# Scaled keys and residual sums on VectorE instead of GpSimd, with new orders on four engines

## What was changed

Sixteen instructions move from GpSimd to VectorE: for each of the four tiles the normalised keys, gk, xk and rs. The lists of TensorE, VectorE and ScalarE and the order of PSUM jobs (PLAN) are written anew; GpSimd keeps its small power chains. The operations and their shapes stay the same. On VectorE the wait ahead of xk is for the read of PSUM job "logs" in place of dec_ready. Of the new orders only the last tiles are shown.

```diff
@@ GpSimd
-            a_scale(2)
-            sums(2)
-            scaled(1, tail, xk, xk_ready, dec_ready)
-            keys(2)
-            scaled(2, bp, gk, gk_ready, bp_ready)
-            scaled(2, tail, xk, xk_ready, dec_ready)
-            a_scale(3)
-            sums(3)
-            keys(3)
-            scaled(3, bp, gk, gk_ready, bp_ready)
-            scaled(3, tail, xk, xk_ready, dec_ready)
+            a_scale(2)
+            a_scale(3)
@@ VectorE, new functions
+            def sums(m):
+                dve.wait_ge(xa_ready, B * (m + 1))
+                dve.wait_ge(st_res, 16 * (m + 1))
+                V.tensor_tensor(rs[:], acc[:], xa[:], ALU.add).then_inc(res_ready, 1)
+            def keys_scaled(m):
+                dve.wait_ge(kv_ready, B * (m + 1))
+                dve.wait_ge(ninv_ready, m + 1)
+                V.tensor_tensor(kn.rearrange("p b (h d) -> p b h d", d=HD), kv[:, :, 0:DI].rearrange("p b (h d) -> p b h d", d=HD),
+                                        ninv[:, 0].rearrange("p (b h) -> p b h", b=B).unsqueeze(3).broadcast_to([P, B, H, HD]),
+                                        ALU.mult).then_inc(kn_ready, 1)
+            def scaled(m, by, dst, rdy, wait):
+                dve.wait_ge(kn_ready, m + 1)
+                dve.wait_ge(wait, m + 1)
+                V.tensor_tensor(dst[:, :, 0], kn.rearrange("p b (h d) -> p b h d", d=HD),
+                                        by[:].rearrange("p (b h) -> p b h", b=B).unsqueeze(3).broadcast_to([P, B, H, HD]),
+                                        ALU.mult).then_inc(rdy, 1)
@@ VectorE, the list from the last attention head on
             att_head(3)
-            out_turn(1)
-            att_back(2)
             att_band(2)
-            att_norm(3)
             att_solve(2)
+            att_norm(3)
             segment(2, 0)
             segment(2, 1)
             segment(2, 2)
-            out_back(1)
             segment(2, 3)
             segment(2, 4)
             segment(2, 5)
+            sums(3)
+            att_norms(3)
+            att_skip(3)
             segment(2, 6)
-            att_norms(3)
             att_rates(3)
             att_decay(3)
+            att_inverse(3)
+            keys_scaled(3)
+            att_loss(3)
+            out_back(1)
             segment(2, 7)
-            att_skip(3)
+            att_bands(3, 0)
             att_turn(3)
-            att_inverse(3)
-            att_loss(3)
+            scaled(3, bp, gk, gk_ready, bp_ready)
+            att_bands(3, 1)
             att_angle(3)
             att_read(2, 0)
-            att_bands(3, 0)
-            att_read(2, 1)
-            att_bands(3, 1)
             att_inputs(3)
             att_frame(3)
-            out_turn(2)
-            att_back(3)
+            att_read(2, 1)
+            scaled(3, tail, xk, xk_ready, FREE["logs"])
             att_band(3)
             att_solve(3)
             segment(3, 0)
             segment(3, 1)
             segment(3, 2)
+            out_turn(2)
             segment(3, 3)
...
@@ TensorE, the same stretch
             xnorm(2)
-            out_of(1, 0)
-            out_of(1, 1)
             branch(2, 1, "g")
             conv(2)
-            pe.wait_ge(ret_ready, 2)
-            nc.tensor.transpose(job("retT", 2)[:, 0:P], ret[:].rearrange("p 4 2 -> p (4 2)"), ident).then_inc(m_full, 1)
             branch(2, 0, "z")
+            queries(2, 0)
+            queries(2, 1)
+            gates(2)
             keys(2, 0)
             keys(2, 1)
-            gates(2)
-            lanes_of(2, "qt", qs, qs_ready, 6)
-            queries(2, 0)
-            queries(2, 1)
             keys(2, 2)
             keys(2, 3)
             skip(2)
+            turned(2, "q")
+            out_of(1, 1)
             logs(2)
-            angles(2)
-            turned(2, "q")
+            pe.wait_ge(ret_ready, 2)
+            nc.tensor.transpose(job("retT", 2)[:, 0:P], ret[:].rearrange("p 4 2 -> p (4 2)"), ident).then_inc(m_full, 1)
             turned(2, "k")
```

More of the change, by code:

```diff
@@ L764, in _ @@
             router(0)
+            for q in range(0, 3):
+                chunk(0, q)
             weights_T(-2)
-            for q in range(0, 13):
+            for q in range(3, 15):
                 chunk(0, q)
             turned_x(-2)
-            for q in range(13, 32):
+            for q in range(15, 32):
                 chunk(0, q)
[L771 to L774, removed]
+            for q in range(0, 6):
                 chunk(1, q)
             xnorm(-1)
-            weights_T(-1)
             keys(-1, 0)
@@ L781, in _ @@
             keys(-1, 3)
-            for q in range(7, 9):
+            for q in range(6, 8):
                 chunk(1, q)
+            table(LOGEXP)
+            router(1)
             branch_in(-1)
@@ L787, in _ @@
             gate(-1)
-            chunk(1, 9)
+            chunk(1, 8)
+            weights_T(-1)
+            queries(-1, 0)
+            for q in range(9, 12):
+                chunk(1, q)
+            queries(-1, 1)
             gates(-1)
[L790 to L793, removed]
             table(LOGEXP)
             norms(-1)
-            for q in range(12, 17):
+            chunk(1, 12)
+            turned(-1, "q", qTt)
+            for q in range(13, 17):
@@ L797, in _ @@
                 chunk(1, q)
             magnitude(-1)
[L799 to L804, removed]
+            for q in range(17, 21):
                 chunk(1, q)
             decays(-1)
+            for q in range(21, 24):
+                chunk(1, q)
+            doubled(-1, gk, gk_ready)
+            turned(-1, "k", kTt)
             for q in range(24, 26):
@@ L808, in _ @@
                 chunk(1, q)
+            lanes_g(0)
+            chunk(1, 26)
+            turning(-1)
             drive(-1)
-            for q in range(26, 31):
+            for q in range(27, 29):
                 chunk(1, q)
-            turning(-1)
+            dots_out(-1, 0)
+            turned_x(-1)
+            for q in range(29, 31):
+                chunk(1, q)
+            doubled(-1, xk, xk_ready)
             chunk(1, 31)
-            dots_out(-1, 0)
             table(LOGEXP)
             router(2)
-            doubled(-1, gk, gk_ready)
@@ L818, in _ @@
[L818 to L821, removed]
+            chunk(2, 0)
             dots_out(-1, 1)
             lanes(0)
+            lanes_x(0)
+            for q in range(1, 4):
+                chunk(2, q)
             xnorm(0)
-            lanes_x(0)
-            for q in range(3, 6):
+            weights_T(0)
+            chunk(2, 4)
+            keys(0, 0)
+            keys(0, 1)
+            for q in range(5, 7):
+                chunk(2, q)
@@ L827, in _ @@
+            keys(0, 2)
+            keys(0, 3)
+            for q in range(7, 9):
                 chunk(2, q)
             branch_in(0)
-            for q in range(6, 8):
+            for q in range(9, 13):
                 chunk(2, q)
-            weights_T(0)
-            for q in range(8, 10):
-                chunk(2, q)
-            keys(0, 0)
-            keys(0, 1)
-            keys(0, 2)
-            keys(0, 3)
             table(SILU)
@@ L840, in _ @@
             gate(0)
-            chunk(2, 10)
             starts(0, 0)
+            for q in range(13, 16):
+                chunk(2, q)
             gates(0)
-            for q in range(11, 13):
-                chunk(2, q)
+            chunk(2, 16)
             lanes_q(0)
-            chunk(2, 13)
+            chunk(2, 17)
             queries(0, 0)
             queries(0, 1)
-            for q in range(14, 16):
-                chunk(2, q)
             table(LOGEXP)
@@ L854, in _ @@
             starts(0, 1)
-            for q in range(16, 20):
-                chunk(2, q)
             turned(0, "q", qTt)
-            for q in range(20, 22):
+            for q in range(18, 22):
                 chunk(2, q)
             magnitude(0)
-            chunk(2, 22)
+            for q in range(22, 25):
+                chunk(2, q)
+            decays(0)
+            chunk(2, 25)
             turned(0, "k", kTt)
-            for q in range(23, 27):
+            for q in range(26, 28):
+                chunk(2, q)
+            drive(0)
+            turning(0)
+            for q in range(28, 30):
                 chunk(2, q)
             turned_x(0)
-            chunk(2, 27)
-            decays(0)
-            drive(0)
-            for q in range(28, 32):
-                chunk(2, q)
-            turning(0)
+            chunk(2, 30)
             doubled(0, gk, gk_ready)
+            chunk(2, 31)
             chunk(3, 0)
@@ L875, in _ @@
             router(3)
-            lanes_g(1)
-            for q in range(1, 3):
-                chunk(3, q)
-            dots_out(0, 0)
-            chunk(3, 3)
-            dots_out(0, 1)
-            chunk(3, 4)
-            lanes(1)
+            dots_out(0, 0)
+            for q in range(1, 5):
+                chunk(3, q)
+            dots_out(0, 1)
+            lanes(1)
```

(407 more changed lines are left out.)

136 lines of the change are left out of this document (51 added, 85 removed), and 50 rows, old and new, of the table PLAN.

## The program it belongs to

```python
x = x + 0.5 * ffn(layernorm(x))      # 8 experts, top 2, 128 -> 512 -> 128, gelu
x = x + attn(layernorm(x))
x = x + 0.5 * ffn(layernorm(x))

def attn(x):
    xn = rms_norm(x)
    z, x_gate, K, V = split(xn @ in_proj_w + in_proj_b)   # 256, 256, 256 (16 heads x 16), 32
    x_conv = silu(causal_conv4(x_gate))
    gates = x_conv @ gate_w + gate_b                      # 7 per head and token
    # from the gates: cbar, sbar (a decay and a rotation), vp_scale, beta, sel_C_gate
    Q = x_conv @ Q_w
    K = K / (norm(K) + 1e-6);  Q = Q / (norm(Q) + 1e-6)   # per head
    Vg = V * vp_scale
    def step(S, inp):                                     # along the tokens, 2 x 16 state per head
        Sd = rotate_and_decay(S, ct, st)
        pred = einsum('bhsd,bhd->bhs', Sd, kt)
        return Sd + bt * (vt - pred)[..., None] * kt[:, :, None, :]
    retrieved = einsum('blhsd,blhd->blhs', Ys, Q) * sel_C_gate
    y = group_norm(retrieved @ readout_w) * silu(z) + D_param * x_conv
    return x + y @ out_w
```

## The kernel as it stood

| what | before |
|---|---|
| median of three runs | 797.91 us (792.69 to 798.76) |
| the profiled execution's own time | 803.21 us |
| its span in the trace | 801.4 us |
| TensorE matmul busy | 687.1 us (86%) |
| VectorE busy | 465.2 us (58%) |
| ScalarE busy | 391.3 us (49%) |
| GpSimd busy | 83.2 us (10%) |

### Its profile

The page is one execution under the profiler, slowest core; times in us unless marked ns, Lnnn a source line. Parts: engine busy times, 40 slices in busy tenths (PEclk is TensorE's granted clock), DMA queues, the critical chain, the costliest instruction groups (busy, mean ns, idle before and its releaser), DMA issues.

```text
span 801.4 us, 11231 instructions
## 1 busy us (share of the span) xinstructions
PE 687.1 (86%) x4022; PEld 553.9 (69%) x4022; DVE 465.2 (58%) x1631; ACT 391.3 (49%) x667; POOL 83.2 (10%) x113
## 2 busy tenths in 40 slices
PE   2999999999998889998884590096899999999997
PEld 2899768876787666875553250043699999999997
DVE  4122227498888888998986978823343433342421
ACT  1554658785486745685524450001343453543542
POOL 2237200120010300003100200000000000000000
PEclk9999999999999989999857696597899999999999
DMA  6120010000100001000000010000100200200000
GB/s 191 46 70 6 1 40 14 1 1 0 54 1 1 1 1 40 1 1 0 1 27 0 14 40 0 0 0 1 40 1 1 54 1 1 53 1 1 14 1 14
DMA packets 17766, 14.76 MB, mean 18 GB/s; under 512 B 1384, under 2 KB 14384, under 8 KB 17712
## 3 DMA queue, kind: packets, MB, share of 16 engines
q1 hardware_dynamic: 17712, 14.05, 6.0%
HBM read 9.86 MB, written 4.19 MB: 18 GB/s over the span
## 4 chain that ended last, share of the span: by engine, by line
PE 41%; DVE 13%; issue 1%; ACT 1%; POOL 0%; DVEq 0%
PE y_ps L1080 16%; PE h_ps L1067 4%; PE h_ps L1035 4%; PE h_ps L1037 4%; PE h_ps L1036 4%; DVE pr L1826 2%; DVE pr L1828 1%; DVE X L1829 1%; DVE cb L1827 1%; DVE G L1817 1%; PE m_ps L1249 1%; DVE prod L1815 1%; PE m_ps L1221 1%; PE m_ps L1230 1%; PE m_ps L1067 1%
## 5 line engine op out<-in xcount | busy, mean ns | idle before, releaser
L1080 PEld LDWEIGHTS y_ps<-w,hb 128*128 128x128 f32 x2048 | 268.3, 194 | 29.2 <-ACT hb L578 4.7
L1080 PE MATMUL y_ps<-w,hb 128*128 128x128 f32 x2048 | 270.9, 277 | 5.8 <-DVE acc L1621 3.1
L578 ACT ACTIVATE hb<-h_ps,cols 128x512 f32<-128x512 f32 x256 | 170.3, 686 | 168.5 <-PE h_ps L1037 167.8
L1621 DVE SCALAR_TENSOR_TENSOR acc<-y_ps,comb,acc 128x128 f32<-128x128 f32 x240 | 67.4, 344 | 120.9 <-PE y_ps L1080 119.8
L1035 PE MATMUL h_ps<-xh,w1h 128*128 128x512 f32 x256 | 126.1, 492 | 0.1
L1037 PE MATMUL h_ps<-xl,w1h 128*128 128x512 f32 x256 | 103.6, 405 | 0.0
L1036 PE MATMUL h_ps<-xh,w1l 128*128 128x512 f32 x256 | 103.3, 403 | 0.0
L547 ACT ACT_TABLE_LOAD x58 | 74.4, 1283 | 1.8 <-PEq L2221 0.8
L1037 PEld LDWEIGHTS h_ps<-xl,w1h 128*128 128x128 f32 x256 | 49.6, 194 | 11.9
L1035 PEld LDWEIGHTS h_ps<-xh,w1h 128*128 128x128 f32 x256 | 50.4, 197 | 7.7 <-ACT hb L578 3.6
L1036 PEld LDWEIGHTS h_ps<-xh,w1l 128*128 128x128 f32 x256 | 50.6, 198 | 1.4 <-issue 0.5
(11 more groups left out here) (308 smaller groups left out, 903.0 us busy)
## 6 DMA issues: line engine op xcount, KB each, us to landing
w1s<-in_w SPq DMA_DIRECT2D x8, 256.0 KB, 2.7
gated<-zt SPq DMA_DIRECT2D x4, 512.0 KB, 3.5
gk<-gated SPq DMA_DIRECT2D x4, 512.0 KB, 4.6
xin<-in_x SPq DMA_DIRECT2D x4, 256.0 KB, 3.1
residual<-rs SPq DMA_DIRECT2D x4, 256.0 KB, 2.3
rs<-residual SPq DMA_DIRECT2D x4, 256.0 KB, 4.8
out_x<-xr SPq DMA_DIRECT2D x4, 256.0 KB, 2.4
win<-in_win SPq DMA_DIRECT2D x1, 400.0 KB, 3.4
```

Source lines behind the costliest of these rows:

```text
L578: nc.scalar.activation(hb[:, q % HBUF, :], hbank(n, q)[:], ACT.Gelu, bias=col("b1", q)).then_inc(gelu_done, 1)
L1080: ins = nc.tensor.matmul(yps[e % YBANKS][:, b * D:(b + 1) * D], hb[:, q % HBUF, b * P:(b + 1) * P], w2[:, e, hc, :], start=(hc == 0 and b ...
L1621: ins = V.scalar_tensor_tensor(dst[:, b, :], yps[e % YBANKS][:, b * D:(b + 1) * D], comb[:, b, e:e + 1], acc[:, b, :], ALU.mult, ALU.add)
```

## On the chip

Change in run time: -4.4%.

| what | before | after |
|---|---|---|
| median | 795.6 us (4 runs, 792.69 to 798.76) | 760.1 us (4 runs, 759.09 to 762.37) |
| ratio, 95% interval | | 0.9557 (0.9506 to 0.9608) |
| span of the profiled execution | 801.4 us | 760.6 us |
| VectorE busy | 465.2 us | 464.7 us |
| GpSimd busy | 83.2 us | 57.1 us |

VectorE took over sixteen instructions and is busy no longer than it was.

The account below looks back on a forecast made before the run. The prediction had TensorE bound the first stage, to about 375 us, VectorE the second, to about 550, and TensorE the third. Pieces and orders gave 798 - 4 - 10 = 784 us, with 8 chances in 10 for 769 to 798.

Parts of the forecast that it names:

- the pieces: Work moved off GpSimd: twelve pieces at 0.6 us return some 7 us of VectorE time; perhaps half, 4 us, reaches the end.
- waits that new orders remove: VectorE's waits of 5.16 and 4.00 us near the last tile: 9 us gained, less about 1 us of new waiting.
- then VectorE alone carries the last two attention tiles, to about 550 us: Second of three stages, from about 375 us: VectorE sets the time, with TensorE idle or at a lower clock.
- an earlier copy of retT, at 404 us: Copy inside the scan, said to hold up the last tile's projections, so that VectorE then waits 5.16 us.
- The 5.16 us wait for the squares: VectorE's wait in the last tile, put down to late projections behind retT's copy at 404 us; counted as removed.
- The wait of 4.00 us: VectorE's later wait, for the lanes; counted with the 5.16 us as 9 us that the new orders gain.
- GpSimd's price: One GpSimd piece costs VectorE about 1.8 us (qd 2.20 against 0.42 us); on VectorE a 1024-element product takes 1.21 us.
- The other orders: New instruction orders around the last tiles: 9 us for two waits, 2 for the turn, less about 1: 10 us.
- the turn of the readout: The readout's turn moves behind the start of the last scan, counted as 2 us gained.
- The way to a slower end: Last tile's normalisation comes after the triangular solve, some 9 us later; VectorE waits, ending at 807 us; slower by over 1%: 0.09.
- The last stage: Third stage, after about 550 us: TensorE runs the second expert layer almost without a gap; unchanged within a microsecond or two.

## Looking back

### Why the prediction was wrong

**The main cause was missed.** The forecast was a gain of 14 us, 4 from the pieces and 10 from waits that new orders remove; 35.5 us were measured. Some 20 of them come from fill matmuls of TensorE, which are there only to keep it at work during the scan and stood behind a wait. TensorE waited 37.0 us for VectorE's copy of the third tile's retT (its transposed readout), which came only at the end of the last scan; then it still ran 56 fill matmuls, 24.4 us, ahead of the transpose that VectorE needed, and VectorE idled 19.77 us. In the old kernel with that copy moved behind the first scan segment, and nothing else, the time fell to 779.5 us, 0.9751 of 800.1. In the new kernel with the fill put back behind the readout products it rose to 788.2 us, 0.9858 of 800.1, where the change has 0.9557: 24 us back.

**The step that failed: "then VectorE alone carries the last two attention tiles, to about 550 us".** VectorE had finished its readout at 527.5 us. From there to 547 us the chain that ended last was TensorE's, in one group of fill matmuls of 24.18 us, whose results nothing reads, and TensorE's list of waits before had one of 37.0 us for a retT copy at its head. So the last 20 us of that stage were TensorE's and not VectorE's, and the sum had no term for them. The prediction had read an earlier copy of retT, at 404 us, and priced that; the one that mattered was the next, at 518.77 us.

**The 5.16 us wait for the squares was no fixed price of the order.** The prediction put it down to the copy at 404 us. In the profiled execution of before TensorE did wait 2.84 us for that copy, and ran the projections behind it at a granted clock of 0.50. The old program with only the later copy moved is the same up to 478 us; in its trace TensorE waited 0.60 us there, ran at 1.00, and VectorE did not wait for the squares at all. So the prediction took what one execution did for a property of the list; how often it comes was not measured. The wait of 4.00 us was a true one: it stays in the old orders, with the pieces on either engine, and in the new ones it is 0.72 us with the pieces on GpSimd and gone with them on VectorE.

**GpSimd's price: the mechanism was right, the sum was not.** That GpSimd's pieces hold up VectorE's instructions was right: with the pieces moved, VectorE's other instructions gave back 18.5 us, against 17.5 us for the pieces themselves. This is 1 us net, not the 7 us that 0.6 us a piece would make, since a piece doesn't always find an instruction to hold up: 18.5 us over sixteen pieces is 1.2 us each, where the one row read had shown 1.8. Yet the end gained more than the 4 us forecast: in the old orders the pieces on VectorE made 789.1 us, 0.9870 of 800.1, or 10.4 us, and in the new orders the pieces on GpSimd cost 6.8 us, though there the intervals leave 2 to 11.5. As far as the traces show, the gain is in VectorE's gaps rather than in its busy time: from the first normalisation to the last bands the gaps were 5.8 us shorter in the old orders (two kernels at the same clock) and 10.5 us shorter in the new, while its busy time moved by less than 2 us. These are single executions, and which gap closed for what was not tried.

**The other orders were overrated.** Ten us were forecast for waits removed and for moving the turn of the readout behind the start of the last scan. With both causes above put into the old orders the kernel took 768.8 us, 0.9617, and the change reached 0.9557: 4.8 us for all the rest (0.5 to 9 by the intervals).

**The way to a slower end did not come.** The fear was that the last tile's normalisation, now behind the triangular solve, would make VectorE wait some 9 us for what hangs on it. It did come after the solve, but the norms waited 0.24 us for the squares, with six of eight scan segments of the tile before between them, and the two key products waited 0.26 and 1.93 us.

**The last stage was right.** It was to stay within a microsecond or two. From the first group statistics to the end it took 249.9 us before and 249.1 after.

### What to carry to other kernels

Work that only fills time must hold nothing up when it is late: ask of every filler what it waits behind in its engine's list, and what waits behind it. Before a stretch is called one engine's, look for the wait with which that engine ends it. And a wait read from one execution should be set beside the granted clock there, and looked for in a second one, before it is put down to the program.

### What the runs showed of the hardware

A piece on GpSimd of 1024 elements, with two inputs, holds up VectorE's products of two tiles in memory for as long as it runs: scan products of 0.24 to 0.27 us took 1.55 and 1.57 us, while reductions of one tile took 0.22 and 0.24 us in the midst of it. Two TENSOR_SCALAR instructions of 64 elements, with one tile as input, were held too: in the kernel before they took 1.86 and 1.70 us beside GpSimd's pieces for the normalised keys and gk of the last tile, and 0.20 us each in the kernel after. It holds the other way too: the residual sum of the last tile took GpSimd 2.81 us in the kernel before, when it came 0.16 us after the start of a VectorE product of 1.85 us, against 1.29 us for the same sum in the first tile; VectorE's next product then took 2.81 us in place of the 1.86 us that it takes one tile later. The Trainium skill, "SBUF — State Buffer", section "Who interferes with whom", states it as "an exclusive lock" on the port pair that the two share: an instruction of VectorE with two SBUF inputs contends with one of GpSimd that reads SBUF, the order of issue decides who blocks, and on trn2 tensor_reduce never contends. These rows agree on each of the three.

The same projections of the last tile ran at a granted clock of 0.50 in one execution, behind a wait of TensorE of 2.84 us, and at 1.00 in another of a program that is the same up to there, behind one of 0.60 us. The 5.16 us of VectorE's waiting were in the first and not in the second.
